# Attention scores in PSUM: the exponential is written to an SBUF tile instead of over its own input

## The chip, the cores and the metric

The kernel runs on one core of a Trainium2 chip. The metric is the time of one execution on the device in microseconds (us), as a median of several. The engines are TensorE (PE, with PEld for its weight loads), VectorE (DVE), ScalarE (ACT), GpSimd (POOL) and SyncE (SP), which issues most DMAs. The engines run their own instruction streams and wait for one another by semaphores.

## What is computed

Two batches of 512 tokens with 1024 channels attend to 1024 context tokens and themselves, with 32 query heads over 8 key/value heads, and then go through a layer of low-rank experts.

```python
def xattn(latents, context, Wq, Wk, Wv, Wo, q_norm_w, k_norm_w):
    kv = jnp.concatenate([context, latents], axis=1)            # 1536 keys
    q, k, v = latents @ Wq, kv @ Wk, kv @ Wv                    # 32 / 8 / 8 heads of 128
    q, k = rms_norm(q, q_norm_w), rms_norm(k, k_norm_w)
    scores = jnp.einsum('bhgqd,bhkd->bhgqk', qg, k) / np.sqrt(128)
    probs = jax.nn.softmax(scores.astype(jnp.float32), axis=-1)
    out = jnp.einsum('bhgqk,bhkd->bhgqd', probs, v)
    return out.reshape(bsz, q_len, 32 * 128) @ Wo
x = x + xattn(layernorm(x), ctx, ...)
x = x + experts(layernorm(x), A, B, Wr)                         # top 16 of 64, rank 16
```

## The kernel before

The program has three phases, in this order on every engine: the projections (`projections`), attention with the output projection (`attention`), and the experts (`experts`). Every product is made of three matmuls over a high and a low half (`split_matmul`, L51 to L53): high by high, high by low and low by high.

Attention runs over key/value heads k = 0 to 8. Inside one k there are 96 numbered slots (`slots(k)`, s), and each engine's loop walks through the same slots and does in slot s the work whose lag fits (`at(k, s, lag, step)`). So the order on each engine is written out by hand, and the lags say how far one stage is behind another. Names that matter:

- A *top* t is one tile of 128 queries of one head against all 1536 keys: three score chunks of 512, in `ps_s[:, t % 2, c, :]`. With two sets of three banks, six of the eight PSUM banks hold scores. A head n has four tops and 12 slots. One k has 8 heads, 4 in each of two batches.
- TensorE, slot 12 + 3t and the next two: the three chunks of scores of top t. In each slot it does first a chunk of scores, then a part of the output projection (`wo_part`, L1074, into ps_m), then one of 12 key tiles of probabilities by values (into ps_o) of the head 18 slots back. Ahead of a score chunk stands the wait of L1050. In the last top of every fourth head the chunks come in the order 1, 2, 0 (`chunks`).
- VectorE: `largest` (L1168) takes the maximum of each chunk, L1199 makes nm from them (slot 13 + 3t), L1180 the reciprocal of the sum, and `low` (L1160) the low half of the probabilities, in two instructions: the first 512 columns, and the other 1024. L1194 adds a finished unit of the output projection to acc.
- ScalarE: the exponential (L1123) over all 1536 columns (slot 15 + 3t) with a sum at its side, the sum's copy (L1126), the high half of the probabilities (L1133, in two instructions), and for each head the copy of ps_o to oraw (L1118) and its high half (L1142).
- GpSimd: the low half of a head's output (L1013), the split of each piece of Wo (L1023, L1026), and scaling and split of the values (L1003, L1006, L1008). All of these read SBUF and write SBUF.
- SyncE: DMA transposes (L926) of the high and low half of each top from `p16` (two buffers) to `pt16`, which TensorE reads, and the loads of keys, queries, values and Wo.

On VectorE the order in a slot 16 + 3t is: first maximum of top t + 1, reciprocal of t, second maximum of t + 1, first low half of t, an addition to acc if there is one, third maximum of t + 1, nm of t + 1, second low half of t.

Of the kernel before, what the change touches and what calls it, by code (L numbers as in the profile page):

```python
# [18 lines left out]
F32 = mybir.dt.float32  # L19
F32R = mybir.dt.float32r  # L20
F16 = mybir.dt.float16
ACT = mybir.ActivationFunctionType
# [3 lines left out]
P = 128  # L26
# [3 lines left out]
SK = SC + SQ  # L30
# [8 lines left out]
CW = 512  # L39
# [619 lines left out]
class Loads:  # L659
# [8 lines left out]
    def __init__(self, nc, ctx, kq16, v16, v_raw, arena_b, k_s, v_s, q_s):  # L668
        def sem(name):
            return ctx.enter_context(nc.semaphore(name))  # L670

        cuts = [0]

        def take(arena, n):
            cuts[0] += n
            return arena[:, cuts[0] - n:cuts[0]]

        nk = 2 * (self.NC + 1) * CW
        self.k16 = kq16[:, 0:nk].rearrange("p (l c t) -> p l c t", l=2, t=CW)
        self.q16 = kq16[:, nk:nk + 4 * SQ].rearrange("p (r l q) -> p r l q", r=2, l=2)  # L680
        self.v16 = v16[:, :].rearrange("p (b l t d) -> p b l t d", b=NB, l=2, t=KT)
        self.v_raw = v_raw[:, :].rearrange("p (t d) -> p t d", t=KT)
        cuts[0] = 0
        self.o_lo = take(arena_b, NB * GRP * SQ).rearrange("p (b h q) -> p b h q", b=NB, h=GRP)
        self.o_first = take(arena_b, 2 * SQ).rearrange("p (h q) -> p h q", h=2)
        self.k_s, self.v_s, self.q_s = k_s, v_s, q_s
        self.s_k = [sem(f"l_k{c}") for c in range(self.NC)]
        self.s_v = [sem(f"l_v{m}") for m in range(self.NV)]
        self.s_q = [sem(f"l_q{r}") for r in range(2)]
        self.s_ehi = sem("a_ehi")  # L690
        self.s_elo = sem("a_elo")
# [27 lines left out]
            self.value(eng, 0, 0, m)  # L719


def attention(nc, sems, stores, banks, small, score_scale, spread, loads, wo, x, wr_t, acc, ident, p16, stage, hgw, norm, s_wr):

# [29 lines left out]
    with ExitStack() as ctx:  # L755
# [277 lines left out]
        def tensor(pe):  # L1033
# [4 lines left out]
            def run(k):  # L1038
                for s in slots(k):
                    y = s - LAG_S  # L1040
                    if exists(k, y):
                        n, e = y // KT, y % KT
                        i, t = e // NCH, y // NCH
                        c = chunks(n, i)[e % NCH]
                        b, r = n % HB // GRP, n % 2
                        if e == 0:
                            pe.wait_ge(loads.s_q[r], k * (8 * HB) + 16 * (n // 2 + 1))
                        if i == 0 and n % GRP == 0:
                            pe.wait_ge(loads.s_k[c], k * (16 * NB) + 16 * (n // GRP + 1))
                        pe.wait_ge(s_lo, tops(k, t - 2, 2) - (1 if c == 0 else 0))  # L1050
                        if isinstance(k, int) and k == 0 and t < 2:
                            pe.wait_ge(loads.s_ehi, banks[t * NCH + c])
                            pe.wait_ge(loads.s_elo, banks[t * NCH + c])
                        kc, qs = loads.key_place(b, c), slice(i * P, (i + 1) * P)
                        split_matmul(nc, ps_s[:, t % 2, c, :], q16[:, r, 0, qs], q16[:, r, 1, qs],
                                     k16[:, 0, kc, :], k16[:, 1, kc, :], True, True).then_inc(s_score, 1)
# [42 lines left out]
        def scalar(act):  # L1099
# [9 lines left out]
            def run(k):  # L1109
                for s in slots(k):  # L1110
# [8 lines left out]
                    t = at(k, s, LAG_EXP, NCH)  # L1119
                    if t is not None:  # L1120
                        act.wait_ge(s_nm, tops(k, t))
                        whole = ps_s[:, t % 2, :, :].rearrange("p c q -> p (c q)")
                        nc.scalar.activation(whole, whole, ACT.Exp, bias=nm[:, t % 2:t % 2 + 1],  # L1123
                                             scale=exp_scale, accum_out=rs[:, t % 2, 0:1]).then_inc(s_exp, 1)
                        act.wait_ge(s_exp, tops(k, t))
                        nc.scalar.activation(rs[:, t % 2, 1:2], rs[:, t % 2, 0:1], ACT.Copy, scale=1.0 / SCALE)\  # L1126
                            .then_inc(s_rs, 1)
                    t = at(k, s, LAG_HI, NCH)
                    if t is not None:
                        act.wait_ge(s_ri, tops(k, t))  # L1130
                        act.wait_ge(s_thi[t % 2], turned(k, t - 2))
                        for part in (slice(0, 1), slice(1, NCH)):
                            nc.scalar.activation(p16[:, t % 2, 0, part.start * CW:part.stop * CW],  # L1133
                                                 ps_s[:, t % 2, part, :].rearrange("p c q -> p (c q)"), ACT.Copy,
                                                 scale=ri[:, t % 2:t % 2 + 1]).then_inc(s_hi, 1)
                    n = at(k, s, LAG_O)
                    if n is not None:
# [14 lines left out]
        def vector(dve):  # L1152
# [6 lines left out]
            def low(k, t, part):  # L1159
                nc.vector.scalar_tensor_tensor(  # L1160
                    p16[:, t % 2, 1, part.start * CW:part.stop * CW],
                    ps_s[:, t % 2, part, :].rearrange("p c q -> p (c q)"), ri[:, t % 2:t % 2 + 1],
                    p16[:, t % 2, 0, part.start * CW:part.stop * CW], ALU.mult, ALU.subtract).then_inc(s_lo, 1)

            def largest(k, t, i):
# [337 lines left out]
def cross_attention_and_experts(nc, x, ctx_t, w_kvq, q_norm, k_norm, wo, a_t, b_r, wr_t, out):  # L1503
# [5 lines left out]
    with ExitStack() as outer:  # L1509
        ident = outer.enter_context(nc.sbuf_tensor("ident", [P, P], F32))  # L1510
        with ExitStack() as early:
# [2 lines left out]
            v_raw = early.enter_context(nc.sbuf_tensor("v_raw", [P, KT * DH], F32))  # L1514
            vx_all = early.enter_context(nc.sbuf_tensor("vx_all1", [P, P], F32))
        arena_a = outer.enter_context(nc.sbuf_tensor("arena_a", [P, DC * SC], F32R))
        arena_b = outer.enter_context(nc.sbuf_tensor("arena_b", [P, DC * SC], F32R))
        rows = outer.enter_context(nc.sbuf_tensor("rows", [P, 2 * SK], F32))
        stage = rows[:, 0:2 * D].rearrange("p (r d) -> p r d", r=2)
# [10 lines left out]
        with ExitStack() as ctx:  # L1530
            acc = ctx.enter_context(nc.sbuf_tensor("acc", [P, NB * QT, D], F32))
            hgw = rows[:, 2 * D:3 * D].rearrange("p (r q) -> p r q", r=2)
            norm = TokenNorm(nc, ctx, acc, arena_a, ident)
            s_wr = ctx.enter_context(nc.semaphore("c_wr"))
            second = attention(nc, outer, stores, banks, small, score_scale, spread, loads, wo, x_rows, wr_t, acc, ident, p16,
                               stage, hgw, norm, s_wr)
            with nc.Block() as block:
                @block.sync
                def _(sp):
                    first[0](sp)  # L1540
                    second[0](sp)

                @block.gpsimd
                def _(pool):
                    first[1](pool)
                    second[1](pool)

                @block.tensor
                def _(pe):
                    first[2](pe)  # L1550
                    second[2](pe)

                @block.scalar
                def _(act):
                    first[3](act)
                    second[3](act)

                @block.vector
                def _(dve):
                    first[4](dve)  # L1560
                    second[4](dve)

            experts(nc, a_t, b_r, acc, ident, stage, hgw, arena_b, norm, s_wr, out_rows)
# [26 lines left out]
```

## Time and profile before

| | |
|---|---|
| median of 3 runs | 2595.99 us (2592.84 to 2597.29) |
| the profiled execution | 2594.34 us, of which its span is 2592.6 us |
| TensorE busy | 2482.5 us (96%) |
| VectorE busy | 1657.4 us (64%) |
| ScalarE busy | 1335.6 us (52%) |
| GpSimd busy | 513.6 us (20%) |

The profile shows one execution. Its times are in us from the start of the span. A busy TensorE is not TensorE at its peak, since matmuls are pipelined and their ends are modelled: two matmuls of 512 columns that follow without a wait start 0.22 us apart, though each is shown with 0.38 us. Where an engine sits idle, the profile names what ended the idle time. For a wait for several semaphores it names the one that came last. "PEclk" is the granted clock of TensorE as a share of its full 2.4 GHz.

### The profile page before, as it was taken

The page shows a single profiled execution, that of the slowest core. Times are in us where ns is not written, and L with a number is a line of the kernel's source. Part 1 is how long each engine was busy: PE and PEld are TensorE (multiplying, and loading weights), DVE is VectorE, ACT ScalarE, POOL GpSimd, SP SyncE. Part 2 cuts the span into 40 slices and gives each one's busy share as a digit, 9 for nine tenths or more (in the row PEclk, how much of TensorE's full clock was granted, in tenths as well). Part 3 has the DMA queues.
Part 4 walks back from the last instruction along what each step waited for, and adds up shares of the span by engine and source line. Part 5 has one row for each costly group of instructions (what it writes and reads, how often), then busy time and mean ns, then how long its engine had stood idle before and what let it go on. Part 6 is the DMA issues. An engine that isn't in the chain of part 4 may idle for free. (4 is left out here: it accounts for less than half of the span.)

```text
span 2592.6 us, 31646 instructions
## 1 busy us (share of the span) xinstructions
PE 2482.5 (96%) x10944; PEld 1577.8 (61%) x10944; DVE 1657.4 (64%) x3125; ACT 1335.6 (52%) x1998; POOL 513.6 (20%) x488
## 2 busy tenths in 40 slices
PE   7999999999999968999999999999999999998999
PEld 6888888888888723444444444444444444446777
DVE  6421366535551178778778887887887788774742
ACT  4321344334441167666667666766666676662210
POOL 1210022222220013203213122132032131221421
PEclk9999999999999989999999999999999999999999
DMA  7642499657882289989999899899899999982411
GB/s 219 161 118 81 98 240 219 156 129 160 194 198 62 81 196 217 186 173 184 179 187 185 173 191 186 163 197 189 167 194 183 180 180 179 190 168 64 129 53 38
DMA packets 1169312, 417.90 MB, mean 161 GB/s; under 512 B 1046784, under 2 KB 1125120, under 8 KB 1169152
## 3 DMA queue, kind: packets, MB, share of 16 engines
q1 hardware_dynamic: 1022944, 369.59, 67.9%
q10 hardware_dynamic: 146208, 46.29, 7.1%
q8 instruction: 87, 1.43, 0.2%
q14 instruction: 73, 0.60, 0.1%
HBM read 138.94 MB, written 46.14 MB: 71 GB/s over the span
## 5 line engine op out<-in xcount | busy, mean ns | idle before, releaser
L1168 DVE TENSOR_REDUCE small<-ps_s 128x1 f32<-128x512 f32 x768 | 526.5, 686 | 140.2 <-PE ps_s L53 134.9
L1123 ACT ACTIVATE ps_s<-ps_s,small 128x1536 f32<-128x1536 f32 x256 | 410.3, 1603 | 278.6 <-DVE small L1199 278.6
L1160 DVE SCALAR_TENSOR_TENSOR rows<-ps_s,small,rows 128x512 f16<-128x512 f32 (+1 forms) x512 | 519.3, 1014 | 37.9 <-ACT rows L1133 21.0
L1133 ACT ACTIVATE rows<-ps_s,small 128x512 f16<-128x512 f32 (+1 forms) x512 | 432.1, 894 | 65.2 <-DVE small L1180 56.6
L51 PE MATMUL ps_s<-kq 128*128 128x512 f16 x768 | 295.3, 385 | 75.9 <-DVE rows L1160 72.0
L51 PE MATMUL ps_o<-pt,v 128*128 128x512 f16 x768 | 298.9, 389 | 4.2 <-DMA pt<-rows 4.2
L51 PE MATMUL ps_u<-w_hi,kvx_hi 128*128 128x512 f32 x768 | 299.1, 389 | 0.0
L53 PE MATMUL ps_u<-w_hi,kvx_lo 128*128 128x512 f32 x768 | 298.8, 389 | 0.0
L52 PE MATMUL ps_u<-w_lo,kvx_hi 128*128 128x512 f32 x768 | 298.8, 389 | 0.0
L52 PE MATMUL ps_s<-kq 128*128 128x512 f16 x768 | 294.5, 383 | 0.0
L53 PE MATMUL ps_s<-kq 128*128 128x512 f16 x768 | 294.4, 383 | 0.0
L52 PE MATMUL ps_o<-pt,v 128*128 128x512 f16 x768 | 291.9, 380 | 0.0
L53 PE MATMUL ps_o<-pt,v 128*128 128x512 f16 x768 | 291.8, 380 | 0.0
L1074 PE MATMUL ps_m<-wo_hi,arena_b 128*128 128x512 f32 x624 | 273.1, 470 | 2.2 <-DVE acc L1194 2.0
L286 POOL TENSOR_TENSOR rows<-kn,rows 128x512 f16<-128x512 f32 x112 | 134.3, 1199 | 642.3 <-ACT rows L391 642.3
L51 PE MATMUL ps_u<-w_hi,arena_a 128*128 128x512 f32 x512 | 204.1, 399 | 14.5 <-DVE arena_b L424 14.5
L385 ACT ACTIVATE kn<-ps_u 128x512 f32<-128x512 f32 x112 | 66.8, 596 | 289.5 <-PE ps_u L53 288.3
L444 DVE TENSOR_REDUCE ss<-kn 128x4 f32<-128x512 f32 x112 | 76.7, 685 | 216.7 <-ACT kn L385 216.6
L52 PE MATMUL ps_u<-w_lo,arena_a 128*128 128x512 f32 x512 | 203.4, 397 | 0.0
L53 PE MATMUL ps_u<-w_hi,arena_b 128*128 128x512 f32 x512 | 203.4, 397 | 0.0
L51 PEld LDWEIGHTS ps_s<-kq 128*128 128x128 f16 x768 | 75.2, 98 | 204.7 <-DVE rows L1160 115.2
L51 PEld LDWEIGHTS ps_o<-pt,v 128*128 128x128 f16 x768 | 74.5, 97 | 190.5 <-issue 155.2
(153 smaller groups left out, 3764.2 us busy)
## 6 DMA issues: line engine op xcount, KB each, us to landing
stage_a<-in_w_kvq SPq DMA_DIRECT2D x48, 1024.0 KB, 5.7
q_s<-t ACTq DMA_DIRECT2D x128, 128.0 KB, 4.3
kq<-q_s SPq DMA_DIRECT2D x64, 256.0 KB, 3.3
w_raw<-in_wo SPq DMA_DIRECT2D x64, 256.0 KB, 3.6
k_s<-t ACTq DMA_DIRECT2D x96, 128.0 KB, 2.2
v_s<-e_v ACTq DMA_DIRECT2D x48, 256.0 KB, 2.3
kq<-k_s SPq DMA_DIRECT2D x48, 256.0 KB, 3.6
v_raw<-v_s SPq DMA_DIRECT2D x48, 256.0 KB, 3.5
```

Of the source, the lines that this page charges most:

```text
L51: nc.tensor.matmul(out, w_hi, x_hi, start=start, stop=False)
L52: nc.tensor.matmul(out, w_hi, x_lo, start=False, stop=False)
L53: return nc.tensor.matmul(out, w_lo, x_hi, start=False, stop=stop)
L286: nc.gpsimd.tensor_tensor(n16[:, n % 2, 1, :], kn[:, n % 2, :], n16[:, n % 2, 0, :], ALU.subtract)\
L385: nc.scalar.activation(kn[:, n % 2, :], ps_u[:, s % RU, :], ACT.Square).then_inc(s_sq, 1)
L444: nc.vector.tensor_reduce(ss[:, n % 2, 0, :], kn[:, n % 2, :].rearrange("p (h d) -> p h d", h=HPC), AX.X, ALU.add).then_inc(s_ssum, 1)
L1074: last = nc.tensor.matmul(wo_bank(k, b, u), o_half[:, qs], w_half[:, h, ws], start=z == 0, stop=z == NP - 1)
L1123: nc.scalar.activation(whole, whole, ACT.Exp, bias=nm[:, t % 2:t % 2 + 1], scale=exp_scale, accum_out=rs[:, t % 2, 0:1]).then_inc(s_exp, 1)
L1133: nc.scalar.activation(p16[:, t % 2, 0, part.start * CW:part.stop * CW], ps_s[:, t % 2, part, :].rearrange("p c q -> p (c q)"), ACT.Copy, ...
L1160: nc.vector.scalar_tensor_tensor(p16[:, t % 2, 1, part.start * CW:part.stop * CW], ps_s[:, t % 2, part, :].rearrange("p c q -> p (c q)"), ...
L1168: nc.vector.reduce_max(mx[:, t % 2, i:i + 1], ps_s[:, t % 2, chunks(t // QT, t % QT)[i], :], AX.X)\
```

## The change

A new SBUF tile `e32` of two tops (2 x 1536 floats per partition) takes the result of the exponential. It lies where the first 3072 columns of `arena_b` are, and what attention keeps in `arena_b` moves behind it. The high and the low half read `e32` and no longer `ps_s`. TensorE's wait before the scores of top t is now for the exponential of top t - 2 and no longer for its low half. The exponential of top t gets two waits more, for the low and the high half of top t - 2, which read the buffer that it writes.

```diff
-        cuts[0] = 0
+        cuts[0] = 2 * SK
         self.o_lo = take(arena_b, NB * GRP * SQ).rearrange("p (b h q) -> p b h q", b=NB, h=GRP)
...
-                        pe.wait_ge(s_lo, tops(k, t - 2, 2) - (1 if c == 0 else 0))
+                        pe.wait_ge(s_exp, tops(k, t - 2))
...
                         act.wait_ge(s_nm, tops(k, t))
-                        whole = ps_s[:, t % 2, :, :].rearrange("p c q -> p (c q)")
-                        nc.scalar.activation(whole, whole, ACT.Exp, bias=nm[:, t % 2:t % 2 + 1],
+                        act.wait_ge(s_lo, tops(k, t - 2, 2))
+                        act.wait_ge(s_hi, tops(k, t - 2, 2))
+                        nc.scalar.activation(e32[:, t % 2, :, :].rearrange("p c q -> p (c q)"),
+                                             ps_s[:, t % 2, :, :].rearrange("p c q -> p (c q)"), ACT.Exp, bias=nm[:, t % 2:t % 2 + 1],
                                              scale=exp_scale, accum_out=rs[:, t % 2, 0:1]).then_inc(s_exp, 1)
...
                             nc.scalar.activation(p16[:, t % 2, 0, part.start * CW:part.stop * CW],
-                                                 ps_s[:, t % 2, part, :].rearrange("p c q -> p (c q)"), ACT.Copy,
+                                                 e32[:, t % 2, part, :].rearrange("p c q -> p (c q)"), ACT.Copy,
...
                 nc.vector.scalar_tensor_tensor(
                     p16[:, t % 2, 1, part.start * CW:part.stop * CW],
-                    ps_s[:, t % 2, part, :].rearrange("p c q -> p (c q)"), ri[:, t % 2:t % 2 + 1],
+                    e32[:, t % 2, part, :].rearrange("p c q -> p (c q)"), ri[:, t % 2:t % 2 + 1],
                     p16[:, t % 2, 0, part.start * CW:part.stop * CW], ALU.mult, ALU.subtract).then_inc(s_lo, 1)
...
         arena_a = outer.enter_context(nc.sbuf_tensor("arena_a", [P, DC * SC], F32R))
+        with ExitStack() as early:
+            e32 = early.enter_context(nc.sbuf_tensor("e32", [P, 2, SK // CW, CW], F32))
         arena_b = outer.enter_context(nc.sbuf_tensor("arena_b", [P, DC * SC], F32R))
```

No instruction moves on its engine; operands and waits change. On ScalarE, at the end of a head in the loop over k (b_nm, b_hi, b_lo, b_pv and so on are the semaphores s_nm, s_hi, s_lo, s_pv), this stood before:

```order
L1118 ACTIVATE oraw<-ps_o,vo 128x512 [waits b_olo,b_pv]
L1123 ACTIVATE ps_s,small<-ps_s,small 128x1536 [waits b_nm]
L1126 ACTIVATE small<-small 128x1 [waits b_exp]
L1142 ACTIVATE o_rest<-oraw 128x512 [waits b_oraw]
L1133 ACTIVATE rows<-ps_s,small 128x512 [waits b_thi1,b_ri]
L1133 ACTIVATE rows<-ps_s,small 128x1024
```

and this stands there now (e is `e32`, rows is `p16`):

```order
L1118 ACTIVATE oraw<-ps_o,vo 128x512 [waits b_olo,b_pv]
L1124 ACTIVATE e,small<-ps_s,small 128x1536 [waits b_hi,b_lo,b_nm]
L1128 ACTIVATE small<-small 128x1 [waits b_exp]
L1144 ACTIVATE o_rest<-oraw 128x512 [waits b_oraw]
L1135 ACTIVATE rows<-e,small 128x512 [waits b_thi1,b_ri]
L1135 ACTIVATE rows<-e,small 128x1024
```

The exponential has two waits more and another destination, and the high half another source. On TensorE, in the same part of the program, a slot reads before:

```order
L51 MATMUL ps_o<-pt,v 128x512 [waits b_thi1,b_tlo0,b_tlo1,b_thi0,b_oraw]
L52 MATMUL ps_o<-pt,v 128x512
L53 MATMUL ps_o<-pt,v 128x512
L51 MATMUL ps_s<-kq 128x512 [waits b_lo]
L52 MATMUL ps_s<-kq 128x512
```

and now:

```order
L51 MATMUL ps_o<-pt,v 128x512 [waits b_thi1,b_tlo0,b_tlo1,b_thi0,b_oraw]
L52 MATMUL ps_o<-pt,v 128x512
L53 MATMUL ps_o<-pt,v 128x512
L51 MATMUL ps_s<-kq 128x512 [waits b_exp]
L52 MATMUL ps_s<-kq 128x512
```

Only the semaphore that the score matmul waits for is another.

## Rows read from the trace of the kernel before

**Rows 1.** Busy time by stretches: from:to, length, each engine, PEclk, DMA share, GB/s.
```profile
1048.00:2323.00 1275.00, 1229.68 (x5469) 612.10 (x5467) 1023.87 (x1937) 881.22 (x1254) 285.75 (x299) 0.99 0.93 182
...
1249.10:1338.20 89.10, 85.88 (x385) 42.82 (x384) 71.90 (x136) 61.84 (x90) 12.46 (x14) 1.00 0.92 171
1338.20:1427.30 89.10, 85.88 (x385) 42.84 (x384) 71.90 (x136) 61.85 (x90) 27.64 (x30) 1.00 0.97 195
```

**Rows 2.** TensorE's waits in the whole span: us in total, times, longest.
```profile
PE ps_s L51 <- DVE rows L1160: 72.0, 79, 10.2
...
PE ps_o L51 <- DMA pt<-rows: 4.2, 5, 1.5
```

**Rows 3.** Timeline of TensorE, VectorE and ScalarE, 1602 to 1610 us: start, length, instruction.
```profile
1606.21 0.38 PE L52 MATMUL ps_o<-pt,v 128*128 128x512 f16 x1
1606.42 0.38 PE L53 MATMUL ps_o<-pt,v 128*128 128x512 f16 x1
1609.11 0.39 PE L51 MATMUL ps_s<-kq 128*128 128x512 f16 x1 [2.31 <-DVE rows L1160]
...
1607.78 1.28 DVE L1160 SCALAR_TENSOR_TENSOR rows<-ps_s,small,rows 128x1024 f16<-128x1024 f32 x1
...
1602.58 1.60 ACT L1123 ACTIVATE ps_s<-ps_s,small 128x1536 f32<-128x1536 f32 x1
```

**Rows 4.** Timeline of TensorE at a shorter wait.
```profile
1587.34 0.39 PE L51 MATMUL ps_s<-kq 128*128 128x512 f16 x1 [0.30 <-DVE rows L1160]
```

**Rows 5.** Timeline of VectorE, two tops one after the other.
```profile
953.85 1.28 DVE L1160 SCALAR_TENSOR_TENSOR rows<-ps_s,small,rows 128x1024 f16<-128x1024 f32 x1
...
958.40 1.28 DVE L1160 SCALAR_TENSOR_TENSOR rows<-ps_s,small,rows 128x1024 f16<-128x1024 f32 x1
```

**Rows 6.** VectorE's waits in the stretch 1249.1 to 1338.2 us.
```profile
DVE small L1168 <- PE ps_s L53: 8.1, 14, 1.2
```

**Rows 7.** Groups of instructions by shape: busy us, mean ns, idle before.
```profile
L1123 ACT ACTIVATE ps_s<-ps_s,small 128x1536 f32<-128x1536 f32 x256 | 410.3, 1603 | 278.6 <-DVE small L1199 278.6
L1133 ACT ACTIVATE rows<-ps_s,small 128x1024 f16<-128x1024 f32 x256 | 283.1, 1106 | 0.0
L1133 ACT ACTIVATE rows<-ps_s,small 128x512 f16<-128x512 f32 x256 | 174.7, 683 | 65.2 <-DVE small L1180 56.6 <-DMA pt<-rows 8.7
L391 ACT ACTIVATE rows<-kn 128x512 f16<-128x512 f32 x112 | 69.7, 623 | 4.7 <-DMA t<-rows 4.5 <-DVE kn L459 0.2
L385 ACT ACTIVATE kn<-ps_u 128x512 f32<-128x512 f32 x112 | 66.8, 596 | 289.5 <-PE ps_u L53 288.3 <-POOL rows L286 1.1
...
L1160 DVE SCALAR_TENSOR_TENSOR rows<-ps_s,small,rows 128x1024 f16<-128x1024 f32 x256 | 327.8, 1280 | 0.0
L1160 DVE SCALAR_TENSOR_TENSOR rows<-ps_s,small,rows 128x512 f16<-128x512 f32 x256 | 191.6, 748 | 37.9 <-ACT rows L1133 21.0 <-DMA pt<-rows 9.2
```

**Rows 8.** L1490 (min/median/max ns), and its timeline beside GpSimd.
```profile
L1490 DVE TENSOR_TENSOR arena_b<-rows,arena_b x16: 691/2161/2830, 2406.5 to 2546.0; 128x512 fp32r<-128x512 f32 x16
...
2427.92 2.82 DVE L1490 TENSOR_TENSOR arena_b<-rows,arena_b 128x512 fp32r<-128x512 f32 x1 [0.70 <-ACT arena_b L1415]
2427.79 2.40 POOL L1324 TENSOR_TENSOR a_lo<-rows,a_hi 128x1024 fp32r<-128x1024 f32 x1
```

**Rows 9.** Timeline of GpSimd and VectorE at the end of a head.
```profile
1605.12 1.27 POOL L1013 TENSOR_TENSOR arena_b<-oraw,o_rest 128x512 fp32r<-128x512 f32 x1 [5.94 <-ACT o_rest L1142]
1605.65 0.75 DVE L1160 SCALAR_TENSOR_TENSOR rows<-ps_s,small,rows 128x512 f16<-128x512 f32 x1 [0.34 <-ACT rows L1133]
```

**Rows 10.** Busy time by stretches, inside a dip of the clock.
```profile
1610.36:1613.77 3.41, 3.41 (x10) 1.66 (x9) 0.78 (x3) 1.69 (x2) 0.00 (x0) 0.50 1.05 239
```

**Rows 11.** A head's last low half, TensorE's use of it, and the transposes' landing.
```profile
1285.62 1.28 DVE L1160 SCALAR_TENSOR_TENSOR rows<-ps_s,small,rows 128x1024 f16<-128x1024 f32 x1
...
1292.04 0.39 PE L51 MATMUL ps_o<-pt,v 128*128 128x512 f16 x1
...
pt<-rows SPq DMA_TRANSPOSE x512, 3.8
```

More of the change, by code:

```diff
@@ L719, in first, with attention @@
             self.value(eng, 0, 0, m)
-def attention(nc, sems, stores, banks, small, score_scale, spread, loads, wo, x, wr_t, acc, ident, p16, stage, hgw, norm, s_wr):
+def attention(nc, sems, stores, banks, small, score_scale, spread, e32, loads, wo, x, wr_t, acc, ident, p16, stage, hgw, norm, s_wr):
     NCH = SK // CW
@@ L1534, in cross_attention_and_experts @@
             s_wr = ctx.enter_context(nc.semaphore("c_wr"))
-            second = attention(nc, outer, stores, banks, small, score_scale, spread, loads, wo, x_rows, wr_t, acc, ident, p16,
+            second = attention(nc, outer, stores, banks, small, score_scale, spread, e32, loads, wo, x_rows, wr_t, acc, ident, p16,
                                stage, hgw, norm, s_wr)
```

## The prediction

> **What bounds the kernel now.** The page's busy shares (96% for TensorE, 64% for VectorE) are means over three phases; the change touches the middle one, attention, from 905 to 2344 us. So I read the table by stretches next. Between 1048 and 2323 us the work repeats every 89.1 us, which is one batch half of a key/value head: 4 heads, 16 score tiles ("tops"). TensorE is busy 85.9 us of each [rows 1]. Stretches alternate between a first kind, with GpSimd busy 12.5 us, and a second kind with 27.6 us. The waits say where TensorE's rest goes: 72.0 us in 79 waits for L1160, the low half on VectorE, and only 4.2 us for the transposes [rows 2].
>
> The timeline shows two sizes of that wait. Once in a stretch there is one of 2.31 us [rows 3]: ps_o's last matmul starts at 1606.42 and the next score matmul at 1609.11, right after the low half that ends at 1609.06. Three times there is one of 0.30 us, as before 1587.34 [rows 4]. Starts of two matmuls without a wait lie 0.22 us apart (1606.21 to 1606.42), though each is shown with 0.38, so the real loss is 1609.11 - 1606.42 - 0.22 = 2.47, and 3 x (0.30 + 0.38 - 0.22) = 1.38, together 3.9 us of 89.1. TensorE's own work is then 85.2 us a stretch.
>
> **The loop on the other engines.** At 945 to 1030 us TensorE has less to do, and another loop sets the pace: VectorE starts the wide low half at 953.85 and again at 958.40 [rows 5], 4.55 us per top. It runs nm, exponential, sum, reciprocal, high half, first low half, last maximum, nm. In the steady stretches VectorE waits 8.1 us per 89.1 for TensorE's scores [rows 6], so this loop needs 89.1 - 8.1 = 81.0 us there, with the additions to acc and the o copies in it.
>
> **The change, part by part.**
> 1. Scores wait for the exponential of two tops before. In [rows 3] that one starts at 1602.58 and takes 1.60, so it is done 2.6 us before TensorE is ready at 1606.8. The low half is what was late, so the waits of 3.9 us go. The room between 81.0 and 85.2 us is 4.2 us a stretch, and after the change it is all that VectorE has.
> 2. New waits on the exponential, for the high and low half of two tops before. The high half is ahead of it on ScalarE itself. The low half is ahead of nm on VectorE (L1160 for t-2 precedes L1199 for t in program order), and the exponential waits for nm anyway. Queued behind the exponential are the sum's copy and the high half, which the reciprocal and the first low half wait for. Nothing is late, so I take 0.
> 3. The exponential writes SBUF. The trace has no such row. 512 more columns cost (1106 - 683) = 423 ns on ScalarE [rows 7], so 1536 columns take 1269 ns and the fixed part is 1603 - 1269 = 334 ns into PSUM, while L1133, which writes SBUF, has 683 - 423 = 260 ns. Bounds for one exponential: 683 + 2 x 423 = 1529 ns from L1133's slope below, and 683 + 1106 = 1789 ns as two instructions above. That is -1.2 to +3.0 us a stretch (x16). I take 1603, since the fixed parts give no reason to expect more.
> 4. The high half reads SBUF. SBUF to SBUF takes 623 ns (L391), PSUM to SBUF 596 (L385) [rows 7]: +27 ns, on the loop 16 times, 0.4 us. If it were the other sign, -0.4.
> 5. The low half now has two tensor inputs in SBUF (e32 and p16). Before, one was in PSUM. Its own length I leave at 748 and 1280 ns [rows 7]; the least for two SBUF inputs is 691 (L1490) [rows 8], the bound below, and no uncontended row gives one above. But [rows 8] show a VectorE instruction with two SBUF inputs beside GpSimd: L1490 starts at 2427.92, 0.13 us after GpSimd's L1324 (2427.79 to 2430.19), and takes 2.82 us instead of 0.69. It ends 0.55 us after GpSimd does, so it stood still. A blocked instruction loses what was left of GpSimd's, less 0.14 us. L1160 of before has a mean of 1280 ns over 256 of its wide form, so it never stood still long, though GpSimd ran beside it as in [rows 9].
>
> The Trainium skill, page "SBUF — State Buffer", section "Who interferes with whom", says that a VectorE instruction with two SBUF inputs and a GpSimd instruction that reads SBUF exclude one another for its whole length, whoever starts first. By that rule, the trace agrees for L1490, and the low half falls under it only after the change. Without the rule and the row the sum would be the full 3.9 us a stretch.
>
> What this costs: in each head GpSimd starts L1013 at 1605.12 and ends at 1606.39, and the first low half wants to start at 1605.65 [rows 9]. Loss 0.74 - 0.14 = 0.6 us, four times a stretch, 2.4 us. Without these four L1013 of 1.27 us GpSimd has 12.5 - 5.1 = 7.4 us in a stretch of the first kind and 22.5 in the second [rows 1]. The other 28 low halves of a stretch meet it with a chance of 7.4/89.1 or 22.5/89.1, and a meeting costs half an instruction of about 1 us less 0.14. That is 28 x 0.083 x 0.36 = 0.9 us, and 28 x 0.25 x 0.36 = 2.5 us. The loop needs 81.0 + 0.4 + 2.4 + 0.9 = 84.7 us in the first kind, just under TensorE's 85.2, and 86.3 in the second, where it takes the lead. With two paces so close some jitter adds up; I take 85.4 and 86.5 us.
>
> The Trainium skill, page "ScalarE: Activation LUTs", section "Step-by-step: what each stage is for", says ScalarE writes PSUM sooner than SBUF. The fixed parts of [rows 7] point the other way here; by that rule the exponential would move toward the upper bound of part 3.
>
> **The sum.** 14.2 stretches, half of each kind: 7.1 x (3.7 + 2.6) = 45 us. After a long wait the granted clock fell to 0.50 for 3.4 us, as at 1610.36 [rows 10]: 1.7 us lost, in 4 of the 14 stretches. Most of these go with the waits: 4 us. The start, 905 to 1048 us, keeps its waits: 9.2 us of VectorE's there are for the transpose queue [rows 7], and the rest is the 4.55 us loop, which no longer has TensorE to hide behind. Some 13 meetings with GpSimd (three to four head copies, the first w and v pieces) cost 4 to 5 us; a top or two starts earlier, 1 to 2 us back. Net 3 us lost. Together 45 + 4 - 3 = 46 us. The profiled execution took 2594.3 us (span 2592.6 and 1.7 around it), 1.7 under the median of 2596.0. Forecast: 2596 - 46 = 2550 us.
>
> **Rivals.**
> A. The loop weighs more: the exponential nearer its upper bound, meetings at worse places. With 2 us more per stretch the gain is 46 - 28 = 18 us, 2578. For it: a blocked first low half also delays nm, hence the next exponential.
> B. The low half isn't blocked, being another operation than L1490, or the blocks fall into the 4.2 us of room. Then 14.2 x 3.9 + 7 = 62 us, 2534. Against it: both inputs are in SBUF as in [rows 8].
> C. The transposes take over. The last low half of a head ends at 1286.90, TensorE wants it at 1292.04, and a transpose lands 3.8 us after its issue, so 1.3 us are left [rows 11]. The DMA share is already 0.92 to 0.97. If VectorE lags by more than that at the end of a head, ps_o's first matmul waits, as at 963 to 1022 us, where there were four such waits of the five [rows 2], with VectorE at the 4.55 us pace. At 57 heads x 0.5 us it is +28: 2578.
> D. Slower: the lock makes VectorE the bound above 89.1 us. It decides from 89.1 - 81.4 = 7.7 us of blocks a stretch, against my 3.3 and 4.9. If GpSimd's instructions lined up with the low halves so that each stretch lost 10 us, it would take 91.4: 14.2 x 2.3 + 5 = +38, 2634 us. For it: nm to low half to GpSimd repeats in step, so a bad meeting repeats in every head.
> E. No change, as another wait takes the 2.3 us over at once: 2594. Nothing in the rows is that late.
>
> **How the numbers follow.** Forecast (2540 to 2565) 0.50, A 0.18, B 0.11, C 0.08, E 0.05, D 0.08. A measurement of this kernel tells about 0.2% (5 us) from no change. Faster 0.87, same 0.05, slower 0.08. The range 2532 to 2590 takes in B, A and C and leaves D, E and a tail out; the bounds of part 3 (-1.2 to +3.0 us a stretch, partly under TensorE) fit in it.
>
> **What would show it.** Steps 1 and 2 are right if TensorE's waits for the low half are gone and none for the exponential above 0.1 us stands in their place. Step 3: the exponential's mean within 1529 to 1789 ns. Step 5: low halves with means well above 748 and 1280 ns, with maxima near 2 us, and those beside GpSimd's L1013 ending 0.6 us after it; GpSimd's own means rise too. The stretches should last 85 to 86 and 86 to 87 us, with VectorE's waits for scores down from 8.1 to 0 to 2 us. Fewer dips of the clock. Wrong would be: low halves at 748 and 1280 (B), a period of 89 or more in the second kind (D), many waits of ps_o for transposes (C).

## The result, and the profile after

| | before | after |
|---|---|---|
| median of 9 runs | 2596.01 us (2592.84 to 2597.55) | 2587.00 us (2583.99 to 2588.83) |
| profiled execution | 2594.34 us | 2583.99 us |
| its span | 2592.6 us | 2582.2 us |

The ratio is 0.9965 (0.9955 to 0.9975): faster by 9 us, where the prediction said 46. The direction was right and the time lies in the range, but the size was off by a factor of five.

TensorE's waits of after, over the whole span (us in total, times, longest), answer to [rows 2]:

```profile
PE ps_s L51 <- ACT e L1124: 20.4, 6, 13.4
PE ps_s L51 <- DMA kq<-k_s: 17.9, 15, 2.8
...
PE ps_o L51 <- DMA pt<-rows: 12.1, 6, 2.8
PE ps_m L1074 <- DVE acc L1196: 9.7, 31, 2.0
```

The 72.0 us of waits for the low half are gone. But two rows are new: score matmuls wait for a **key load** (15 times, once in a stretch), and the output projection's first matmul waits for the **addition to acc** (31 times). In [rows 2] neither had any weight. The first row holds six waits at the start of attention. In the steady part alone (1048 to 2310 us) these are left of TensorE's waits, and VectorE waits for scores 45.0 us in 14.2 stretches, 3.2 us a stretch against 8.1 in [rows 6]:

```profile
PE ps_s L51 <- DMA kq<-k_s: 15.1, 14, 1.7
PE ps_m L1074 <- DVE acc L1196: 7.4, 29, 0.5
...
DVE small L1170 <- PE ps_s L53: 45.0, 76, 2.2
```

The view by stretches (columns as in [rows 1]) of the whole steady part, then of one stretch of each kind:

```profile
1048.00:2312.80 1264.80, 1237.27 (x5493) 611.14 (x5492) 1085.89 (x1943) 901.32 (x1261) 331.44 (x300) 1.00 0.94 184
...
1248.00:1336.60 88.60, 86.30 (x385) 42.58 (x383) 74.92 (x136) 62.64 (x89) 14.69 (x13) 1.00 0.89 172
1336.60:1425.40 88.80, 86.56 (x386) 42.80 (x385) 76.60 (x137) 63.09 (x89) 31.92 (x29) 1.00 0.97 196
```

These two stretches are 88.6 and 88.8 us long where they were 89.1. VectorE is busy 3.0 to 4.7 us more in it (71.9 in [rows 1]), GpSimd 2.2 to 4.3 us more.

**Where the 10.4 us of the two spans come from.** I take the first ps_o matmul of heads 6 and 62 as marks, 14 stretches apart. In the profile of after they are

```profile
1070.41 0.39 PE L51 MATMUL ps_o<-pt,v 128*128 128x512 f16 x1
...
2309.15 0.39 PE L51 MATMUL ps_o<-pt,v 128*128 128x512 f16 x1
```

Between them lie 1238.7 us, 88.48 a stretch. Before, they stood at 1065.05 and 2319.11: 1254.1 us, 89.58 a stretch. Ten of those 14 stretches last 89.1 us, and four last 90.6 to 90.8, in which TensorE's granted clock fell to 0.50 (1.2 of its 2.4 GHz) for some 3.4 us ([rows 10]). One of each kind, before (columns as in [rows 1]):

```profile
1520.00:1609.11 89.11, 85.89 (x384) 42.82 (x385) 71.91 (x136) 61.84 (x89) 28.95 (x32) 1.00 0.98 194
1609.11:1699.86 90.75, 87.54 (x384) 43.51 (x385) 71.90 (x136) 61.84 (x89) 11.14 (x11) 0.98 0.88 167
```

After the change no such dip is left between the marks. So 15.4 us are gained there, of which (89.58 - 89.10) x 14 = 6.7 us are the four dips and (89.10 - 88.48) x 14 = 8.7 us are shorter waits. Ahead of the first mark 1070.41 - 1065.05 = 5.4 us are lost. The rest of the program is the same to 0.4 us.

**The durations.** The groups by shape of after, columns as in [rows 7]:

```profile
L1124 ACT ACTIVATE e<-ps_s,small 128x1536 f32<-128x1536 f32 x256 | 417.4, 1630 | 266.2 <-DVE small L1201 264.6 <-issue 1.4
L1135 ACT ACTIVATE rows<-e,small 128x1024 f16<-128x1024 f32 x256 | 290.0, 1133 | 0.0
L1135 ACT ACTIVATE rows<-e,small 128x512 f16<-128x512 f32 x256 | 183.8, 718 | 64.2 <-DVE small L1182 53.6 <-DMA pt<-rows 10.6
...
L1162 DVE SCALAR_TENSOR_TENSOR rows<-e,small,rows 128x1024 f16<-128x1024 f32 x256 | 346.3, 1353 | 0.0
L1162 DVE SCALAR_TENSOR_TENSOR rows<-e,small,rows 128x512 f16<-128x512 f32 x256 | 246.3, 962 | 56.0 <-ACT rows L1135 44.2 <-DMA pt<-rows 11.2
```

The exponential costs 27 ns more, the high half 35 and 27 ns, the low half 214 and 73 ns. The last two figures aren't a longer operation but a stopped one, for the shortest is as short as before. The minimum, median and maximum of all low halves (before 741, 1016 and 1283 ns):

```profile
L1162 DVE SCALAR_TENSOR_TENSOR rows<-e,small,rows x512: 741/1279/2209, 912.4 to 2323.5; 128x512 f16<-128x512 f32 x86, 128x1024 f16<-128x1024 f32 x85
```

**The two new waits in the timeline.** The last top before a batch half ends, of after (start, length, instruction, idle time before it):

```profile
1249.39 1.27 POOL L1013 TENSOR_TENSOR arena_b<-oraw,o_rest 128x512 fp32r<-128x512 f32 x1 [5.51 <-ACT o_rest L1144]
1249.96 1.25 DVE L1162 SCALAR_TENSOR_TENSOR rows<-e,small,rows 128x512 f16<-128x512 f32 x1 [0.38 <-ACT rows L1135]
1251.13 0.67 DVE L1196 TENSOR_TENSOR acc<-acc,ps_m 128x512 f32<-128x512 f32 x1
1251.34 0.38 PE L53 MATMUL ps_s<-kq 128*128 128x512 f16 x1
1251.95 0.71 PE L1074 MATMUL ps_m<-wo_hi,arena_b 128*128 128x512 f32 x2 [0.23 <-DVE acc L1196]
...
1252.58 1.30 DVE L1162 SCALAR_TENSOR_TENSOR rows<-e,small,rows 128x1024 f16<-128x1024 f32 x1
1252.89 2.02 POOL L1008 TENSOR_TENSOR v<-v_raw,v 128x512 f16<-128x512 f32 x1
...
1255.44 0.89 SPq L703 DMA_DIRECT2D v_raw<-v_s  x1
1256.38 0.95 SPq L697 DMA_DIRECT2D kq<-k_s  x2
...
1258.75 0.38 PE L53 MATMUL ps_o<-pt,v 128*128 128x512 f16 x1
1260.37 0.39 PE L51 MATMUL ps_s<-kq 128*128 128x512 f16 x1 [1.24 <-DMA kq<-k_s]
```

Line by line: GpSimd's L1013 runs from 1249.39 to 1250.66. The first low half starts beside it at 1249.96 and takes 1.25 us instead of 0.75, so it stood still 0.5 us. Behind it in VectorE's order comes the addition to acc, and the output projection's next matmul waits for that. It starts 0.61 us after the score matmul ahead of it (1251.34 to 1251.95). Where nothing is waited for, these two start 0.03 us apart (1255.84 and 1255.87), so 0.58 us are lost where the waits view shows 0.23 (a matmul's shown length reaches into the wait). Then the wide low half meets GpSimd again, and this time GpSimd is the one that stands still: L1008 takes 2.02 us for what took a mean of 1.16 before.

Further on, SyncE reaches the two key loads at 1256.38. The score matmul that reads the first one would go 0.22 us after 1258.75, and goes at 1260.37: 1.40 us lost. In SyncE's order these loads stand behind a transpose that waits for the wide low half (ended 1253.88) and behind a value load. In the profile of before they were issued at

```profile
1255.12 0.95 SPq L697 DMA_DIRECT2D kq<-k_s  x2
...
1260.27 0.38 PE L51 MATMUL ps_s<-kq 128*128 128x512 f16 x1
```

that is 5.15 us ahead of the same matmul, at a median of 3.9 us from issue to landing in the profile of after. The stall of 2.31 us ([rows 3] show it elsewhere; here it ended at 1252.68) stood between the issue's condition and the need, and gave the load its time.

### The profile page after: what moved, and what is told of

Its sections match the earlier page's. It is cut to its first block and busy times, and to the rows that moved or that the text cites. A ratio compares the mean times of both kernels' runs of the same rounds, so it can differ in the third digit from the quotient of the medians.

```text
span 2582.2 us, 31902 instructions
## 1 busy us (share of the span) xinstructions
PE 2488.0 (96%) x10944; PEld 1577.6 (61%) x10944; DVE 1720.5 (67%) x3125; ACT 1353.2 (52%) x1998; POOL 564.3 (22%) x488
## 5 line engine op out<-in xcount | busy, mean ns | idle before, releaser
L1162 DVE SCALAR_TENSOR_TENSOR rows<-e,small,rows 128x512 f16<-128x512 f32 (+1 forms) x512 | 592.7, 1158 | 56.0 <-ACT rows L1135 44.2
L1124 ACT ACTIVATE e<-ps_s,small 128x1536 f32<-128x1536 f32 x256 | 417.4, 1630 | 266.2 <-DVE small L1201 264.6
L1135 ACT ACTIVATE rows<-e,small 128x512 f16<-128x512 f32 (+1 forms) x512 | 449.9, 925 | 64.2 <-DVE small L1182 53.6
L51 PE MATMUL ps_s<-kq 128*128 128x512 f16 x768 | 293.9, 383 | 39.6 <-ACT e L1124 20.4
L51 PE MATMUL ps_o<-pt,v 128*128 128x512 f16 x768 | 299.2, 390 | 12.1 <-DMA pt<-rows 12.1
L1074 PE MATMUL ps_m<-wo_hi,o_rest 128*128 128x512 f32 x368 | 186.6, 507 | 4.4 <-DVE acc L1196 1.7
```

The source lines that it names most:

```text
L51: nc.tensor.matmul(out, w_hi, x_hi, start=start, stop=False)
L1074: last = nc.tensor.matmul(wo_bank(k, b, u), o_half[:, qs], w_half[:, h, ws], start=z == 0, stop=z == NP - 1)
L1124: nc.scalar.activation(e32[:, t % 2, :, :].rearrange("p c q -> p (c q)"), ps_s[:, t % 2, :, :].rearrange("p c q -> p (c q)"), ACT.Exp, bia ...
L1162: nc.vector.scalar_tensor_tensor(p16[:, t % 2, 1, part.start * CW:part.stop * CW], e32[:, t % 2, part, :].rearrange("p c q -> p (c q)"), r ...
```

## The experiments

"Before" and "after" are the two kernels; each was timed beside the kernel before on the same chip. "Narrowed", "addition first" and the other short names are explained below. "Mean stretch" is between the two marks above: 89.58 us for before, 88.48 for after.

| kernel | median, us | ratio to before | mean stretch |
|---|---|---|---|
| after, score wait put back | 2654.80 | 1.0228 (1.0208 to 1.0249) | 93.04 |
| after, GpSimd narrowed | 2560.67 | 0.9869 (0.9852 to 0.9885) | 86.66 |
| before, GpSimd narrowed | 2596.33 | 1.0004 (0.9995 to 1.0013) | 89.45 |
| after, key loads earlier | 2572.27 | 0.9914 (0.9899 to 0.9929) | 87.42 |
| after, narrowed, keys earlier | 2548.92 | 0.9823 (0.9808 to 0.9837) | 85.90 |
| after, addition first | 2556.64 | 0.9849 (0.9834 to 0.9864) | 86.68 |
| after, keys earlier, addition first | 2547.92 | 0.9819 (0.9805 to 0.9834) | 85.98 |
| the same, acc loaded later | 2546.93 | 0.9810 (0.9796 to 0.9825) | 85.99 |
| after, keys earlier, L1013 later | 2560.39 | 0.9871 (0.9853 to 0.9889) | 86.72 |
| after, all three moves | 2559.51 | 0.9864 (0.9849 to 0.9879) | 86.80 |
| before, both moves | 2562.68 | 0.9867 (0.9850 to 0.9883) | 87.34 |
| before, addition first | 2563.86 | 0.9876 (0.9860 to 0.9893) | 87.34 |

### The two halves of the change apart

```diff
-                        pe.wait_ge(s_exp, tops(k, t - 2))
+                        pe.wait_ge(s_lo, tops(k, t - 2, 2) - (1 if c == 0 else 0))
```

> The exponential still goes to e32, but the score matmul waits for the low half again, as in the kernel before. Theory 1 (low halves that read two SBUF tensors stand still while GpSimd reads SBUF, and TensorE then gets that lateness by other waits): here it gets it by the old wait as well, so slower than the kernel before, by 0.5 us or more in each of the 14 stretches, 2600 to 2630 us. Rival (reading SBUF costs nothing, the changed kernel merely meets the next waits): within 3 us of 2596.

With the exponential in SBUF but the banks still held for the low half, the kernel takes 2654.8 us, 59 us more than before and 25 us above the range of my theory. TensorE waits longer for the low half than in [rows 2]:

```profile
PE ps_s L51 <- DVE rows L1162: 111.4, 129, 9.8
```

So the move to SBUF alone costs 59 us, and the earlier release of the banks brings 68. The change is the difference of two large terms, and the small result is no sign of a small effect. The low halves last 1376 and 938 ns on average in this kernel, 286 ns a top more than before, and ScalarE's three instructions 27, 27 and 36 ns more each. How the 59 us divide between the two isn't shown, since this kernel was not run with GpSimd's work narrowed.

### Without the lock

GpSimd's splits of Wo, of the values and of the head outputs are cut from 512 columns to 16 behind the first heads, so most of these low halves are left out of the result.

```diff
+                        if k > 0:
+                            raw, hi, lo = raw[:, 0:16], hi[:, 0:16], lo[:, 0:16]
...
+                        w = 16 if k > 1 or (k == 1 and n >= 0) else SQ
```

> The changed kernel, with GpSimd's operations in attention narrowed to 16 columns from the second key/value head on; it leaves out most of the low halves of Wo, of the values and of the head outputs. Theory 1: with GpSimd gone, the low halves are back at 748 and 1280 ns, the addition to acc comes in time, TensorE's waits for it go, and the key load is issued earlier. The stretches shrink from 88.3 to about 85.5 us, total 2587 - 12 x 2.8 = 2553 us (2545 to 2565). Rival 1 (the longer chain of exponential and high half from SBUF, not GpSimd, is what is late): 2580 to 2590. Rival 2 (the key load binds by itself): waits for kq stay near 1.2 us a stretch, total about 2565 to 2572.

> The kernel before with the same narrowing of GpSimd's operations (same parts left out). Theory 1: before, nothing on VectorE took two SBUF tensors in attention, so GpSimd's length doesn't matter: 2596 within 4 us. If GpSimd's work itself cost something by another way (its own lateness), it would be faster by 10 us or more.

In after the cut brings 26 us, in before nothing. So GpSimd's work does hinder after and didn't hinder before: the lock is new with the change and weighs 26 us. The low halves are all but back at their old 1280 and 748 ns, though they still read two SBUF tensors (the first head's GpSimd work is not narrowed):

```profile
L1166 DVE SCALAR_TENSOR_TENSOR rows<-e,small,rows 128x1024 f16<-128x1024 f32 x256 | 328.7, 1284 | 0.0
L1166 DVE SCALAR_TENSOR_TENSOR rows<-e,small,rows 128x512 f16<-128x512 f32 x256 | 197.1, 770 | 49.8 <-ACT rows L1139 37.9 <-DMA pt<-rows 11.0
```
Of TensorE's waits, those for the addition are gone in this kernel (2.5 us in 3 are left), those for the keys stay:

```profile
PE ps_s L51 <- DMA kq<-k_s: 17.6, 15, 2.5
...
PE ps_m L1078 <- DVE acc L1200: 2.5, 3, 2.0
```

So the lock reached TensorE through the addition, and the key wait is a loss of its own. That is theory 1 with rival 2 beside it: theory 1 had the key wait go too.

### The key loads

The loads of key chunks 1 and 2 are issued two slots and one slot earlier, behind the same waits for the scores that free their places.

```diff
-                    if s == start + LAG_S - 1:
-                        for c in range(1, NCH):
+                    for c in range(1, NCH):
+                        if s == start + LAG_S - 4 + c:
                             sp.wait_ge(s_score, tiles(k, start - NCH + c - 1))
                             loads.key(sp, k, b, c)
```

> The changed kernel, with the loads of key chunks 1 and 2 put two slots and one slot earlier in SyncE's order, ahead of the transposes and the value load that they stood behind. Theory (the new waits for kq come from that order: the load stands behind a transpose that waits for the low half): the waits of 15 to 18 us for kq go, about 1.1 us a stretch, 2587 - 14 = 2573 us (2568 to 2580). Rival (the lateness only moves on, to the addition to acc or the transposes, since VectorE's loop sets the pace): within 3 us of 2587.

The key waits disappear, the others stay as they were or grow (the first row was 12.1 us in 6), and a stretch shortens by 1.06 us, as the theory had it (2572 against 2573 us):

```profile
PE ps_o L51 <- DMA pt<-rows: 17.0, 10, 4.0
...
PE ps_m L1074 <- DVE acc L1196: 9.4, 29, 2.0
```

With the lock taken out as well (the narrowed GpSimd, which leaves the same low halves out):

> The changed kernel with GpSimd's operations narrowed to 16 columns from the second head on (most low halves of Wo, values and head outputs left out) and the key loads earlier. Theory 1 (the shared lateness of VectorE and the order of the key load are the only two things between the changed kernel and TensorE's own 85.2 us a stretch): stretches of 85.2 to 85.6 us, 2545 us (2540 to 2550). Rival (a third wait follows): stretches of 86 or more, 2555 or more.

2548.9 us, within theory 1's range, but with a stretch of 85.90 where it wanted 85.2 to 85.6: something small is left.

### The addition ahead of the first low half

On VectorE, in the same slot, the addition to acc comes before the first low half instead of behind it.

```diff
+                    if wo_part(k, s):
+                        ...
+                            nc.vector.tensor_tensor(part, part, wo_bank(k, b, u), ALU.add).then_inc(s_add, 1)
                     if t is not None:
                         dve.wait_ge(s_hi, tops(k, t, 2) - 1)
                         dve.wait_ge(s_tlo[t % 2], turned(k, t - 2))
                         low(k, t, slice(0, 1))
```

(The same block is taken away from its place behind `low`.)

> The changed kernel with the key loads earlier and the addition to acc ahead of the first low half on VectorE. Theory 1: the addition no longer stands behind the blocked low half, TensorE's 9.4 us of shown waits (some 2 us a stretch from start to start) for it go: 2572 - 20 = 2552 us (2545 to 2562). Rival (the loop of VectorE sets the pace, the order inside it doesn't matter): within 4 us of 2572, with other waits in TensorE.

> The changed kernel with the addition to acc ahead of the first low half, and nothing else. If the two new waits are each worth what their order costs and don't hide one another: 2587 - 24 = 2563 us. Rival (they stand in for one another, with the key load the longer one once the other is gone): 2575 us or more, with waits for kq of over 18 us.

With both moves 2547.9 us (theory 1), as fast as the narrowed GpSimd with the keys earlier, though all of GpSimd's work is done. The low halves still stand still, 1348 and 903 ns on average, but TensorE no longer waits for an addition behind them:

```profile
L1162 DVE SCALAR_TENSOR_TENSOR rows<-e,small,rows 128x1024 f16<-128x1024 f32 x256 | 345.1, 1348 | 0.3 <-ACT rows L1135 0.3
L1162 DVE SCALAR_TENSOR_TENSOR rows<-e,small,rows 128x512 f16<-128x512 f32 x256 | 231.3, 903 | 27.9 <-ACT rows L1135 16.1 <-DMA pt<-rows 10.8
```

TensorE's first rows of waits in this kernel (the narrowed one with the keys earlier has 20.8 us in 13 for the transposes), and a stretch in which it isn't held up at all:

```profile
PE ps_o L51 <- DMA pt<-rows: 21.9, 13, 3.6
PE ps_s L51 <- ACT e L1124: 18.8, 5, 13.0
...
1249.10:1334.30 85.20, 85.18 (x385) 43.16 (x384) 73.71 (x136) 62.88 (x88) 12.54 (x11) 1.00 0.95 180
```

The addition alone, without the key move, brings 1.80 us a stretch and 30 us in all, the largest single piece; the waits for keys then stay at 20.2 us in 15. My expectation of 2563 for it was 6 us too high. Narrowing GpSimd alone brought 1.82 a stretch: taking the lock away and taking the addition out from behind it do the same.

### Moving GpSimd's instruction instead

L1013 waits until the first low half is done, so the two no longer meet.

```diff
                         pool.wait_ge(s_ohi, heads(k, n))
+                        if not (last_units(k) and 4 * n + 9 >= 0):
+                            pool.wait_ge(s_lo, tops(k, 4 * n + 9, 2) - 1)
```

> The changed kernel with the key loads earlier and GpSimd's low half of a head's output (L1013) held until the first low half of that top is done, so that the two don't meet there. Theory 1 (the meeting with L1013, 0.5 us in each head, is what makes the addition to acc late): the first low halves beside it fall from 1.25 to 0.75 us, the mean of the 512-column form from 964 to about 840 ns, and the time from 2572 to 2558 us (2550 to 2565). Rival (meetings only shift to the wide low half): its mean rises above 1400 ns and the time stays within 4 us of 2572.

> All three edits. Theory 1: TensorE's own pace with few waits left, 2548 us (2542 to 2556), at or a little under the better of the two single ones. Rival: no better than they are, as the rest of the meetings sets it, 2555 to 2572.

This is as theory 1 had it: the first low half is down to 874 ns, the wide one doesn't grow (1326), and the waits for the addition fall from 9.4 us in 29 to 2.5 in 2. But a new wait stands there, since the output projection needs L1013's result at once:

```profile
PE ps_m L1076 <- POOL arena_b L1015: 6.2, 14, 0.5
```

With the addition moved too it is 8.0 us in 14, and the kernel is 12 us slower than with the two moves alone, so here the rival came. To let VectorE be blocked is cheaper in this place than to make GpSimd wait.

### The order without the change

The two moves are made on the kernel before, then the addition alone.

> The kernel before (exponential into PSUM, scores wait for the low half), with both moves of order, the key load and the addition to acc. Theory (the gain of 48 us needs both the freed banks and the order): no better than before, since the addition now stands ahead of the first low half that the scores wait for: 2596 to 2610 us. Rival (the order alone is worth the gain): 2550 to 2575 us.

> The kernel before with one move alone: VectorE's addition to acc goes ahead of the first low half; the key loads stay where they were. Theory 1 (the 33 us that both moves gave before come from the addition: the output projection's first matmul waited for it, and that wait stood behind the 2.31 us one): 2562 to 2566 us, TensorE's waits for the low half down from 72 to about 54 us, none for keys above 5 us, a stretch of about 87.3 us. Theory 2 (the key loads carry part of it, as soon as the low half's waits are short): 2570 to 2580 us, with 10 us or more of waits for keys. Theory 3 (neither alone, the stall of 2.31 us is set by the low half's own order): 2590 to 2597 us.

My expectation for the first missed: the old kernel too gets 33 us faster by its order. The second settles which move does it, by its theory 1. The addition alone gives 2563.9 us; the key loads add nothing that can be told apart (0.9876 against 0.9867). Of TensorE's waits with the addition first, over the whole span and between 1048 and 2288 us:

```profile
PE ps_s L51 <- DVE rows L1160: 54.7, 36, 11.8
...
PE ps_s L51 <- DVE rows L1160: 26.0, 14, 1.9
```

The many short waits ([rows 4]) are gone, and the one wait of 2.31 us in each stretch is 1.87. VectorE's order shows why. Before, it sat idle 0.34 us for the high half ([rows 9]) and did the addition after the first low half; now the addition fills that idle time, and all behind it comes some 0.4 us sooner. In [rows 7] the first low half has 21.0 us of waits for the high half, here 0.8:

```profile
L1160 DVE SCALAR_TENSOR_TENSOR rows<-ps_s,small,rows 128x512 f16<-128x512 f32 x256 | 191.2, 747 | 19.2 <-DMA pt<-rows 10.8 <-ACT rows L1133 0.8
```

Of the 2.24 us a stretch (89.58 to 87.34) 0.48 are the four dips of the clock, which are gone here too; every stretch now lasts 87.3 us.

What is left is the longer wait. It alone is what holding the banks costs in this order: its matmul starts at 1594.96 after 1592.72, 2.24 - 0.22 = 2.0 us, and the stretch is 87.3 where 85.2 is TensorE's own.

```profile
1592.72 0.38 PE L53 MATMUL ps_o<-pt,v 128*128 128x512 f16 x1
1594.96 0.39 PE L51 MATMUL ps_s<-kq 128*128 128x512 f16 x1 [1.87 <-DVE rows L1160]
```

The change made on top of the moved addition gives 2556.6 instead of 2563.9 (0.9849 against 0.9876), and on top of both moves 2547.9 instead of 2562.7 (0.9819 against 0.9867): 7 and 15 us by the medians, 7 and 12 by the ratios. Both times the two kernels were timed on different chips, and in the first case the intervals overlap a little, so those 7 us are the less certain.

### The start of attention

The load of acc (4 MB) is issued in slot 34 and no longer at the head of attention.

> The changed kernel with both moves, and the 4 MB load of acc put from the head of attention to slot 34 of the first head. Theory (the wait of 9 to 13 us at the start is the transposes' queueing behind this load): TensorE's long wait at 923 us shrinks by some 8 us, and the time goes from 2548 to 2540 us (2535 to 2543). Rival (something else holds the first transposes, or the load now delays the keys of the second batch and later transposes): within 3 us of 2548.

2546.9 us: no difference from the kernel without this move, as the rival had it. TensorE's wait of 13.0 us for the exponential at 923 us is gone, and one of 11.9 us for a transpose stands later in its place:

```profile
PE ps_o L51 <- DMA pt<-rows: 30.9, 12, 11.9
...
PE ps_s L51 <- ACT e L1125: 9.6, 6, 3.4
```

The long wait goes where the load goes: the load delays transposes in either place.

## Why the prediction was wrong, point by point

**Bound of the kernel and step 1, the waits that go.** Right: the low half no longer holds the scores. TensorE's own work of 85.2 us a stretch was right too; the run with both moves has stretches of 85.2 us with TensorE busy 85.18.

**Step 2, the new waits on the exponential.** Right in the steady part: none is left there. At the start there are 20.4 us of waits for the exponential, in the place of 25.2 us for the low half before.

**Steps 3 and 4.** Right within the bounds: 1630 ns against 1603 (bounds 1529 to 1789), the high half +35 and +27 against +27. The fixed parts that I compared from [rows 7] belong to two different operations and pointed the wrong way, with SBUF as the cheaper destination. The Trainium skill, page "ScalarE: Activation LUTs", section "Step-by-step: what each stage is for", has SBUF as the slower destination for ScalarE; the trace of after agrees for the exponential, by 27 ns.

**Step 5, the lock.** Its mechanism was right. First low halves beside L1013 end late by 0.5 us (I said 0.6), the maximum is 2209 ns, and GpSimd's means rise. In total the low halves have grown by 214 + 73 = 287 ns a top, 4.6 us a stretch, against my 3.3 and 4.9. The Trainium skill, page "SBUF — State Buffer", section "Who interferes with whom", says that either side may be the one that waits; the trace agrees, with L1008 at 2.02 us beside the wide low half. The run with the narrowed GpSimd shows that it is GpSimd's work that does it.

**The step that failed** is what stood behind these: "The room between 81.0 and 85.2 us is 4.2 us a stretch, and after the change it is all that VectorE has." It took lateness on VectorE as free until it fills this room, as if only VectorE's total counted, and so put the waits of TensorE for single instructions behind the blocked one at nothing. For rival E I wrote "Nothing in the rows is that late", having looked at the exponential and the transposes alone. Two waits stood closer:

- The addition to acc. It is in VectorE's order behind the first low half, and ps_m's next matmul waits for it. The profile of before shows how close it was. It follows the low half of 1605.65 ([rows 9]):

```profile
1606.32 0.68 DVE L1194 TENSOR_TENSOR acc<-acc,ps_m 128x512 f32<-128x512 f32 x1
```

  It ends at 1607.0. Without the 2.31 us stall the scores would start at 1606.64 and the output projection's matmul 0.46 us after them, at 1607.1. The room was 0.1 us at most, and the lock takes 0.5. This step costs 1.80 us a stretch, 25 us over the 14 stretches, 30 in all.
- The key load. Its room was made by the very stall that the change removes. It costs 1.06 us a stretch, 15 us in all.

Together they are 88.48 - 85.98 = 2.50 us a stretch. My mean of 85.95 (85.4 and 86.5) lay 3.15 below 89.10, and 0.62 of that was measured; the two waits are the missing 2.5. With both orders mended a stretch is 85.98 and the kernel takes 2547.9 us, so the forecast of 2550 was that of a kernel in which nothing stood behind the blocked instruction. That the numbers agree so well is partly luck. I put the longer second kind down to the lock, and the run with the narrowed GpSimd and the keys earlier has a mean of 85.90 as well; in the fastest kernel with all of GpSimd's work, the waits left between 1048 and 2275 us are 7.5 us in 8 for the transposes, half a microsecond a stretch, which is rival C's mechanism in small.

**The smaller terms.** I expected 4 us from fewer dips of the clock. Between the marks all four are gone, worth 6.7 us, so this term was right in kind and too small. In the whole execution there are 8 dips where there were 9, since more fall into the start and one comes after attention. The start lost 5.4 us where I had 3. I had its waits unchanged, but those of ps_o for the transposes grew there from 3.7 us in 4 to 11.9 in 5, and three of its dips after lie between 960 and 1030 us. Before and after, from 945 us on:

```profile
945.00:1048.00 103.00, 90.74 (x405) 39.49 (x405) 88.28 (x169) 80.78 (x115) 25.01 (x26) 1.00 1.06 206
...
945.00:1048.00 103.00, 89.60 (x379) 39.28 (x378) 87.89 (x162) 77.68 (x109) 27.68 (x25) 0.94 1.00 198
```

**The rivals.** The time lies near rival E, which I gave 0.05, though not for its reason alone: two waits took over, for an engine's order and a queue's order. Rival A has the right direction (its 2578 is 9 us short) but names the exponential and the bad meetings. B and D didn't happen, and C's waits came to 0.2 us in the steady part of after; the run with the wait put back has a stretch of 93.04 us, above the 89.1 at which D begins, though by another path: there the scores wait for the blocked low half itself.

**Still open.** How the 5.4 us at the start divide between the waits and the clock, and why the long wait there has grown from 10.2 to 13.4 us. The load of acc stands in the same place before and after, and moving it only moves the wait. What else than the transposes' waits and the clock lies between 85.2 and 85.98 us a stretch wasn't tried.

## What to carry to other kernels

When a wait is removed, list everything that stands in program order behind the instruction that was waited for, and in each DMA queue behind what waits for it, and compare each one's end with the need as it will be without the stall: a stall gives time to all that lies behind it. An engine's slack over a period says nothing of an instruction that another engine wants 0.1 us later. Before a buffer is added to release a bank sooner, it pays to try the order first: one addition moved ahead of one low half gave 32 us without any change of buffers (some 7 of them from dips of the clock that went with the waits), more than three times what the change gave.

## What the runs showed that I had not expected

- A change that moves a VectorE operand from PSUM to SBUF cost 59 us in 2596 when nothing else was done, and 39 us of it show in TensorE's waits for the low half (72.0 to 111.4 us).
- A stretch with 88.48 us and one with 85.98 us have the same blocked low halves within 60 ns (962 and 903, 1353 and 1348). In this kernel the lock costs time only through what is queued behind the blocked instruction.
- Stalled engines feed one another: of the two low halves in the timeline, one is blocked by GpSimd (0.5 us) and the next blocks GpSimd (0.9 us), in the space of 5 us.
